# Five residual tiles a slab and first-layer expert weights in two half-row loads, in an attention and mixture-of-experts kernel

**Profiler page.** How to read it: one execution, slowest core, us unless ns; L and a number is a source line. 1 busy time by engine, 2 the same in 40 slices (tenths; PEclk the granted TensorE clock), 3 DMA queues, 4 the chain that set the end, 5 groups by cost and what they waited for, 6 DMA issues and landing times.

```text
span 1616.9 us, 22326 instructions; the slowest of 8 cores (1580.7 to 1616.9 us)
## 1 busy us (share of the span) xinstructions
PE 1488.5 (92%) x7417; PEld 677.9 (42%) x7417; DVE 587.8 (36%) x1324; ACT 424.5 (26%) x579; POOL 546.8 (34%) x577
## 2 busy tenths in 40 slices
PE   5999999899999999995977799999999899999995
PEld 1444444344444444442433344444444344444342
DVE  3777677554445445433621122221122212222100
ACT  2776355223122212121111121222222112221121
POOL 2115465311022123022422344444443254444342
PEclk9999999899999999997989999999999999999998
DMA  9997969735999999999299987799799997799785
GB/s 178 229 234 156 162 86 108 106 111 100 165 154 164 172 159 173 164 134 144 90 321 227 160 136 126 125 227 184 123 244 253 120 167 140 132 252 154 192 143 78
DMA packets 230928, 262.60 MB, mean 162 GB/s; under 512 B 168784, under 2 KB 169168, under 8 KB 228752
## 3 DMA queue, kind: packets, MB, share of 16 engines
q0 software_dynamic: 68640, 165.58, 60.3%
q1 hardware_dynamic: 162176, 95.59, 29.6%
HBM read 608.09 MB, written 100.14 MB: 438 GB/s over the span
## 4 chain that ended last, share of the span: by engine, by line
PE 72%; DMA 17%; issue 3%; DVE 3%; POOL 2%; SPq 1%; ACT 1%; DVEq 0%; POOLq 0%; ACTq 0%
PE P L882 22%; PE P L896 12%; PE P L717 6%; PE P L802 6%; PE P L814 6%; PE P L672 6%; PE P L851 5%; DMA ht<-hr 5%; PE P L647 4%; DMA out<-yb,tidx 3%; DMA g<-ln_rows,tidx 3%; DMA wC<-ew_bf,widx 2%; DMA out<-xsC 1%; PE P L701 1%; DMA xsC<-x 1%
## 5 line engine op out<-in xcount | busy, mean ns | idle before, releaser
L1251 DVE TENSOR_TENSOR hr<-sR,P 128x1024 bf16<-128x1024 f32 x69 | 84.3, 1221 | 607.8 <-PE P L882 607.8
L1424 ACT ACTIVATE yb<-P,tw 128x1024 f32<-128x1024 f32 x69 | 76.9, 1114 | 436.3 <-PE P L896 418.6
L882 PE MATMUL P<-wA,gt 128*128 128x512 bf16 x832 | 183.8, 379 | 2.8 <-DMA wA<-ew_bf,widx 2.8
L882 PE MATMUL P<-wC,gt 128*128 128x512 bf16 x736 | 162.6, 379 | 1.5 <-DMA wC<-ew_bf,widx 1.5
L558 POOL DMA_INDIRECT out<-yb,tidx x69 | 111.9, 1622 | 139.6 <-DMA out<-yb,tidx 102.6
L882 PE MATMUL P<-wB,gt 128*128 128x512 bf16 x640 | 142.8, 382 | 10.8 <-DMA wB<-ew_bf,widx 10.8
L717 PE MATMUL P<-wp,xT 128*128 128x512 bf16 x512 | 118.1, 385 | 20.5 <-DVE xsC L1034 19.6
L647 PE MATMUL P<-wq_sb,xT 128*128 128x512 bf16 x512 | 121.4, 393 | 5.1 <-DVE w L955 2.8
L882 PEld LDWEIGHTS P<-wA,gt 128*128 128x128 bf16 x832 | 81.3, 98 | 100.9 <-issue 3.3
L474 POOL TENSOR_SCALAR cols<-cols 128x1 f32<-128x1 f32 x32 | 5.9, 185 | 347.7 <-DVE cols L928 347.4
L802 PE MATMUL P<-xT,fc 128*128 128x512 bf16 x512 | 120.9, 379 | 2.8 <-ACT xT L1353 2.8
(11 more groups left out here) (175 smaller groups left out, 1761.4 us busy)
## 6 DMA issues: line engine op xcount, KB each, us to landing
ew_bf<-ew POOLq DMA_DIRECT2D x6, 4096.0 KB
xr<-x SPq DMA_DIRECT2D x32, 512.0 KB, 9.0
ew_bf<-ew POOLq DMA_DIRECT2D x6, 2048.0 KB
ln_rows<-ln SPq DMA_DIRECT2D x32, 256.0 KB, 11.9
xT<-xt POOLq DMA_DIRECT2D x7, 1024.0 KB, 39.8
xsC<-x SPq DMA_DIRECT2D x10, 512.0 KB, 14.5
out<-xsC SPq DMA_DIRECT2D x10, 512.0 KB, 22.8
xsA<-x SPq DMA_DIRECT2D x8, 512.0 KB, 11.5
```

The lines of the kernel that those rows point to most:

```text
L882: ins = t.matmul(Pm[m][:, h*512:(h+1)*512], gt_v[n % 6][:, c, :], w13_v[k][:, m, c, h*512:(h+1)*512], start=(c == 0), stop=(c == NC_K - 1))
L1251: v.tensor_tensor(out=hr_b[n % 4][:], in0=sR[:], in1=Pm[1][:], op=OP.mult).then_inc(s_hrow, 1)
L1424: s_.activation(out=y_b[n % 3][:], in_=Pm[2][:], func=AF.Copy, scale=tw[:, i:i+1]).then_inc(s_yev, 1)
```

**Timings so far.**

- time, median of 3 (lowest to highest): 1637.96 us (1630.69 to 1640.84)
- the profiled execution's own time; span of its slowest core: 1618.48 us; 1616.9 us
- spans of the 8 cores: 1580.7 to 1616.9 us
- TensorE busy: 1488.5 us (92%)
- VectorE, ScalarE, GpSimd busy: 36%, 26%, 34%
- TensorE busy in 400 to 700 us, granted clock: 300.00 of 300 us, 1.00
- TensorE busy in 700 to 800 us, granted clock: 79.41 of 100 us, 0.90
- TensorE busy in 800 to 900 us, granted clock: 69.72 of 100 us, 0.90
- TensorE busy in 1200 to 1300 us, granted clock: 92.56 of 100 us, 0.97
- share of the DMA engines in 400 to 700 us and 800 to 900 us: 1.01 and 1.00

**Reference program.**

```python
# x: (8, 4096, 1024), one batch row per core
def attn(x):                                   # on layernorm(x)
    q, k, v = x @ Wq.T, x @ Wk.T, x @ Wv.T
    gq = sum_tokens(q * softmax(q / 32))       # softmax over features
    p  = gq * k
    gk = sum_tokens(p * softmax(p / 32))
    return q + (gk * v) @ Wr.T
def ffn(xt):                                   # on layernorm(x), 6 experts, top 2
    probs = sigmoid(xt @ gate_w.T + gate_b)
    w, idx = top_k(probs, 2);  w = w / (sum(w) + 1e-8)
    y = sum_e ge[:, e] * ((silu(xt @ ew1[e].T) * (xt @ ew3[e].T)) @ ew2[e].T)
    z = (silu(xt @ fc1.T) * (xt @ fc2.T)) @ fc3.T
    return y + z
x = x + attn(layernorm(x))
out = x + ffn(layernorm(x))
```

**Patch.** Residual tiles are made five a slab instead of four, so that the fillers stand in slabs 0 to 5 and none in 6 and 7; four row buffers (E) are added over the part of xT that the first slabs have used. Routing, ranking, list scatters and the copies of the weights are placed anew to follow, and the tables and the selection of the first six expert tiles move from slab 7 to slab 6. The first-layer weights of an expert tile are gathered in two loads of half rows (m = 0 and m = 1), each with its own index table and its own semaphore; a later tile's halves are loaded behind `t_r1` and `t_r3` instead of both behind `t_r3`. The first loads of the three streams are issued in another order. The diff, cut to its core:

```diff
+        slotE = overlay([(f"xsE{i}", DM, F32) for i in range(4)])
...
+        widx2 = [ft0[:].bitcast(U32), ft1[:].bitcast(U32)]
...
-        s_w13 = [sem(f"s_wone{i}") for i in range(3)]
+        s_w13 = [[sem(f"s_wone{i}"), s_xt[i]] for i in range(3)]
+        XT_LANDED = [0, 16]
...
-        slots = [sW0, sW1] + slotA + slotC + slotD
-        slot_ix = list(range(14)) + [0, 1] + list(range(2, 14)) + [0, 1, 6, 7]
-        s_sl = [sem(f"s_sl{i}") for i in range(14)]
-        s_os = [sem(f"s_os{i}") for i in range(14)]
+        slots = [sW0, sW1] + slotA + slotC + slotD + slotE
+        NSL = len(slots)
+        slot_ix = list(range(16)) + [2, 3, 16, 17, 4, 5, 6, 7, 10, 11, 8, 9, 0, 1, 12, 13]
...
-        fillers = lambda s: [n for n in range(4*s + LEAD, 4*s + LEAD + 4) if n < NT]
+        fillers = lambda s: [n for n in range(5*s + LEAD, 5*s + LEAD + 5) if n < NT]
+        fill = lambda s: fillers(s) + [None] * (5 - len(fillers(s)))
...
+        SCATTER_AT = {(0, 3): 0, (1, 3): 1, (2, 1): 2, (3, 1): 3, (4, 0): 4, (4, 3): 5,
+                      (5, 0): 6}
+        RANK_AT = {(0, 5): 0, (1, 5): 1, (2, 1): 2, (3, 1): 3, (3, 12): 4, (4, 5): 5,
+                   (5, 1): 6, (5, 12): 7}
...
                     k = slot_ix[n]
-                    if n >= 14:
+                    if visit(n):
                         y.wait_ge(s_os[k], 16 * visit(n))
+                    elif k >= 14:
+                        y.wait_ge(t_h3, 8 * (1 + (k - 14) // 2))
...
                 for s in range(NSLAB):
-                    for f in fillers(s):
-                        if f + 2 < NT - 2:
+                    for q, f in enumerate(fillers(s)):
+                        if f + 2 < NT:
                             x_load(f + 2)
-                        row_store(f)
+                        if q < 4:
+                            row_store(f)
+                    if s == NSLAB - 2:
+                        y.wait_ge(s_os[7], 16 * slot_ix.count(7))
+                        y.wait_ge(s_lsc, 16 * 64)
+                        y.dma_start(
+                            out=lst[:],
+                            in_=list_hbm.rearrange("(p n) two -> p (n two)", p=128)
+                            ).then_inc(s_ll, 16)
...
-                        if s == NSLAB - 3 and tt >= 2:
-                            x_load(NT - 4 + tt)
-                    if s == NSLAB - 2:
-                        y.wait_ge(s_lsc, 16 * 64)
-                        y.dma_start(
-                            out=lst[:],
-                            in_=list_hbm.rearrange("(p n) two -> p (n two)", p=128)
-                            ).then_inc(s_ll, 16)
+                        if tt == 1 and len(fillers(s)) == 5:
+                            row_store(fillers(s)[4])
...
+                copy13(2)
                 for n in range(LEAD):
                     ln2_scale(n)
                 for s in range(NSLAB):
                     for q, f in enumerate(fillers(s)):
                         ln2_scale(f)
-                        if q == 0 and s < 4:
-                            copy13(2 + s)
-                        if q == 0 and 3 <= s < 6:
-                            copy2(2 * s - 6)
-                        if q == 1 and 3 <= s < 6:
-                            copy2(2 * s - 5)
-                        if q == 2:
-                            if s >= 1:
-                                scatter(s - 1)
-                    if s == NSLAB - 2:
-                        scatter(NSLAB - 3)
-                        scatter(NSLAB - 2)
-                        scatter(NSLAB - 1)
+                        if q == 0 and s < 3:
+                            copy13(3 + s)
+                        if q < 3 and 3 <= s < 5:
+                            copy2(3 * (s - 3) + q)
+                        if (s, q) in SCATTER_AT:
+                            scatter(SCATTER_AT[s, q])
+                scatter(NSLAB - 1)
...
-                def load13(n):
+                last_half = g.to_reg(2 * NE * 128 - 1)
+                t13_half = t13_hbm.rearrange("r (m f) -> (r m) f", m=2)
+
+                def load13(n, m):
                     k, t = ORDER[n], tile_of(n)
                     g.indirect_dma_start(
-                        out=w13[k][:], out_offset=None, in_=t13_hbm,
-                        in_offset=bass.IndirectOffsetOnAxis(ap=widx[:, t:t+1], axis=0),
-                        bounds_check=last_row, oob_is_err=False
-                        ).then_inc(s_w13[k], 16)
+                        out=w13[k][:, m*NC_K*DM:(m+1)*NC_K*DM], out_offset=None,
+                        in_=t13_half,
+                        in_offset=bass.IndirectOffsetOnAxis(ap=widx2[m][:, t:t+1], axis=0),
+                        bounds_check=last_half, oob_is_err=False
+                        ).then_inc(s_w13[k][m], 16)
...
-                        for k in range(14):
+                        for k in range(NSL):
...
-                g.wait_ge(t_h3, 32)
-                load13(0)
-                for p in range(2):
-                    g.wait_ge(s_l2[p], 16 * ((NT - LEAD) // 2))
-                for n in range(LEAD):
-                    g.wait_ge(s_ld[n], 16)
-                for n in range(3):
-                    g_rows(n)
                 g.wait_ge(t_h3, 48)
+                for k in range(14, NSL):
+                    g.wait_ge(s_os[k], 16 * slot_ix.count(k))
+                load13(0, 0)
+                load13(0, 1)
                 load2(0)
                 for k in range(2, 6):
                     g.wait_ge(s_os[k], 16 * slot_ix.count(k))
                 g.wait_ge(t_r, NT)
-                load13(first_of_stream[1])
-                g_rows(3)
+                load13(first_of_stream[1], 0)
+                load13(first_of_stream[1], 1)
+                for p in range(2):
+                    g.wait_ge(s_l2[p], 16 * ((NT - LEAD) // 2 + 1))
+                for n in range(2, LEAD):
+                    g.wait_ge(s_ld[n - 2], 16)
+                for k in range(8, 10):
+                    g.wait_ge(s_os[k], 16 * slot_ix.count(k))
+                for n in range(4):
+                    g_rows(n)
+                load13(first_of_stream[2], 0)
+                load13(first_of_stream[2], 1)
                 g_rows(4)
                 for k in range(10, 14):
                     g.wait_ge(s_os[k], 16 * slot_ix.count(k))
                 load2(first_of_stream[1])
+                g.wait_ge(t_y, 8 * NSLAB)
+                load2(first_of_stream[2])
                 for n in range(NTILE):
                     for m in second[n - 1] if n else []:
                         y_scatter(m)
                     if n + 5 < NTILE:
                         g_rows(n + 5)
                     if later(n) is not None:
+                        g.wait_ge(t_r1, n + 1)
+                        load13(later(n), 0)
                         g.wait_ge(t_r3, n + 1)
-                        load13(later(n))
-                    if n == 1:
-                        g.wait_ge(t_h3, 8 * NSLAB)
-                        load13(first_of_stream[2])
-                    if n == 3:
-                        g.wait_ge(t_y, 8 * NSLAB)
-                        load2(first_of_stream[2])
+                        load13(later(n), 1)
...
-                        if s == NSLAB - 1 and j == 0:
+                        if s == NSLAB - 2 and j == 0:
...
+                        elif j < 2 and fill(s - 1)[2 + j] is not None:
+                            gate(fill(s - 1)[2 + j])
+                        elif j == 2 and fill(s - 1)[4] is not None:
+                            turn(fill(s - 1)[4])
+                        elif j == 3 and fill(s - 1)[4] is not None:
+                            gate(fill(s - 1)[4])
...
+                        if k == 2 and fl[4] is not None:
+                            r_mm(fl[4])
...
-                    t.wait_ge(s_w13[k], 16 * (st + 1))
                     for m in range(2):
+                        t.wait_ge(s_w13[k][m], XT_LANDED[m] + 16 * (st + 1))
...
-                    v.scalar_tensor_tensor(out=widx[:], in0=ft1[:], scalar=-4096.0,
-                                           in1=ft3[:], op0=OP.mult, op1=OP.add
-                                           ).then_inc(s_tab, 1)
+                    chain(v.scalar_tensor_tensor(out=ft3[:], in0=ft1[:], scalar=-4096.0,
+                                                 in1=ft3[:], op0=OP.mult, op1=OP.add))
+                    v.tensor_copy(out=widx[:], in_=ft3[:])
+                    v.tensor_scalar(out=widx2[0], in0=ft3[:], scalar1=2.0, scalar2=None,
+                                    op0=OP.mult)
+                    chain(v.tensor_scalar(out=widx2[1], in0=ft3[:], scalar1=2.0,
+                                          scalar2=1.0, op0=OP.mult, op1=OP.add))
+                    v.memset(cols[:, 63:64], 0.0).then_inc(s_tab, 1)
...
+                    if s == NSLAB - 2:
+                        if at == 0:
+                            tables_a()
+                        if at == 1:
```

(164 more changed lines are left out.)

**Estimate beforehand.** TensorE was taken to set the pace in slabs and expert tiles, so only its waits between the stages could pay: about 45 us removed, 7 us against, 1638 - 38 = 1600 us, 8 times in 10 between 1585 and 1632.

**Effect.** New time over old: 0.9707, so faster.

| | before | changed |
|---|---|---|
| median of 4 (lowest to highest), us | 1634.33 (1622.19 to 1640.84) | 1613.94 (1579.37 to 1748.49) |
| ratio, 95% interval | | 0.9707 [0.9617, 0.9797] |
| second comparison, on another chip: median, us | 1636.51 (11 runs) | 1612.9 (6 runs) |
| ratio, 95% interval | | 0.9778 [0.9726, 0.9831] |

What follows compares the result with a forecast made beforehand.

Steps and rivals of the forecast that it cites:

- The late rows, 19.6 us: Last filled slab: TensorE waits 19.6 us for a residual tile's rows behind store and load; all of it should go.
- the lower clock behind them, 2.9 us: Next residual product after that wait: 6.39 us instead of 3.49 at the lower clock; the 2.9 us should go.
- The waits of the first expert tiles for their first-layer weights: Start of expert stage: waits of 2.8 and 10.8 us for wA and wB should go, with loads a slab earlier.
- Half of the 17.1 us for the second layer's transposed rows: Start of expert stage: half the 17.1 us wait stays, as the third stream's weights still load around then.
- 7 us against, for squeezed routing and GpSimd's queue: Estimated cost: microsecond waits in a slab's output half, a second-layer load holding GpSimd's queue, one more gather a tile; 7 us together.
- Halves loaded earlier help little: Expert tiles' reloads: loading half rows of first-layer weights earlier helps a reload little; no size given.
- The sum, 38 us: Whole kernel: about 45 us removed, 7 us of new costs against, so 1638 - 38 = 1600 us.
- The other side: Five busy slabs each wait some 10 us for rows, expert start keeps its 30: 1665 us; slower by over 1% 0.07.

**Why the time fell as forecast while three of the forecast's terms missed.**

The main cause of the measured gain is that TensorE no longer waits for the rows of the last residual tiles. In the kernel before, tile 30's buffer came free only after a store of 22.20 us, the load took another 20.47, and TensorE stood 8.4 to 21.7 us by core. With two spare row buffers added to the kernel before, and nothing else of the change, that wait went and the time was 0.9853 [0.9812, 0.9895] of before; the whole change gave 0.9778 [0.9726, 0.9831] on the same chip. So the late rows are about two thirds of it (1.47 of 2.22 points; two and three executions, so that the share may be anything from two fifths to all).

- **The late rows, 19.6 us, and the lower clock behind them, 2.9 us.** Right in mechanism, and in size for the rows: on undisturbed cores (the four of the die without the unexplained waits of the last section) the wait was 11.6 to 21.7 us and is gone. For the clock, the same products from the first residual to the first expert product took 469.76 us busy on one core before and 467.13 on one after, 2.6 us less, with a granted clock of 1.00 instead of 0.97; by the medians of the undisturbed cores whose products are all on record (three each) it is 1.1 us (469.7 and 468.6).
- **The waits of the first expert tiles for their first-layer weights (buffers wA and wB), 13.6 us, were to go, since the loads get a whole slab of time.** This step failed. The first loads are indeed in time, but a new wait of 8.6 to 14.7 us for wA came at the third expert tile, on every core. Its load moves nothing, but stands in GpSimd's queue behind a wait for the last slab's stores and behind 4 MB of second-layer weights. With those loads moved behind it the idle time there fell from 8.6 to 14.7 us to at most 0.5 us. The forecast had named a second-layer load that waits for the last stores and holds up GpSimd's queue, and priced it inside a total of 7 us, without asking what stands behind it.
- **Half of the 17.1 us for the second layer's transposed rows.** This term was mis-sized from one core: before, cores 0 to 2 waited 3.5 to 9.2 us for them in all, core 3, the slowest, 27.4. Afterwards core 5 had no such wait up to 905 us, but the idle time in the first 110 us of the expert stage was the same as before (12.4 to 15.3 us on three cores before, 12.5 to 14.7 after). The term gave a typical core nothing.
- **7 us against, for squeezed routing and GpSimd's queue.** Too small: the routing alone cost about 5 us (idle time in the slabs other than the row wait was 4.8 to 8.0 us on undisturbed cores and became 8.8 to 11.6), and the 8.6 to 14.7 us behind GpSimd's queue came on top.
- **Halves loaded earlier help little.** Right: with whole-row loads put back, core 5 took 477.60 us from the first residual to the first expert product and 742.90 from there to the last one, for 475.90 and 746.00 with halves.
- **The sum, 38 us.** The terms that held, on a typical undisturbed core, make 16 to 17 us (19.6, and 1.1 to 2.6 for the clock, less 5), and the median span of the undisturbed die fell by 16.8 (1591.7 to 1574.9 us). The measured time is that of the slowest core and fell by 2.2 to 2.9%, 36 to 48 us. On the second chip, over the executions that its ratio counts (seven and three), the median of all eight cores fell by 28.7 us (1604.6 to 1575.9) and the slowest core by 40.4 (1634.4 to 1594.0), so part of the gain is the slowest core's alone; why that median fell by 12 us more than in the profiled pair stays open. In the profiled execution of before that core stood 25 us behind its die's median (1616.9 for 1591.7), with waits that its neighbours did not have. The forecast took its terms from that straggler, which brought the sum near the result for a reason that it had not given: that it came so near is luck.
- **The other side, that full DMA engines would starve the five busy slabs.** It did not happen: undisturbed cores ran the stretch at a DMA share of 0.90 to 0.92 with 8.8 to 11.6 us idle.

What the order of five tiles a slab adds to the spare buffers is not settled. One candidate is the earlier list of tokens: with the buffers alone and tables in the last slab, VectorE waited over 18 us for the list on 3 of 8 undisturbed cores, and TensorE about 15 for VectorE; with the whole change none did. But over those eight cores the stretch from the first residual to the first expert product averages 477.5 us with the buffers alone and 476.8 with the whole change. The other candidate is the slowest core's expert stage: the largest total of a core's waits for DMA from 800 us on was 46.2 us before, 58.0 and 74.0 in the two profiled executions with the buffers alone, and 32.2 and 33.3 in the two of the whole change, whose first weight loads start earlier. No run tries either alone.

The Trainium skill, "DMA: Bandwidth & Descriptors", section "Two DMAs through the same engine are not ordered", says that within one queue of one DMA engine descriptors start in order. The trace agrees as far as it goes: the empty load issued behind 4 MB held TensorE until 14.7 us after the issue of its first half, and the one issued ahead of them was in time for a product 9.4 us after it.

**What to carry to other kernels.**

When a load waits for a store out of the same buffer, count both transits as the busy DMA engines take them (here 22 + 20 us); two more buffers over memory that is already dead bought about two thirds of this gain. A load that moves nothing still takes its place in its queue, so issue what the next product waits for ahead of anything large, and never put it behind a wait for something unrelated. Take the terms of a sum from a typical core and ask separately why the slowest core is slowest.

**What the runs showed of the hardware.**

In all eight profiled executions ScalarE and VectorE on the four cores of one die had waits in the slab stage that no event of their own core ended ("remote"), and the other die had none or few (at most 13 us a core): before, 48 to 67 us a core on cores 4 to 7 and none on 0 to 3; in the changed kernel 65 to 192 on cores 0 to 3 and none on 4 to 7, and on the second chip 71 to 177 on cores 4 to 7. ScalarE's largest on core 3 of the changed kernel (us in total, times, longest):

```profile
ACT silu L1394 <- remote: 52.4, 5, 13.2
ACT xT L1381 <- remote: 49.0, 4, 13.3
```

On that core the stretch from the first residual to the first expert product took 523.3 us, against 475.9 on core 5, more than the change saves. What these waits are was not tried; they are why two kernels are compared here by the cores of an undisturbed die.
